# A scatter stage with a halved first block, padding from another queue, earlier loads and smaller bias rows

## The edit

The first block is cut into two of 512 rows; the loops over blocks are unrolled. x of the first block is loaded ahead of the constants, and x of block k + 2 is asked for as soon as block k is normalized, before the waits for block k's slots. The zero rows behind each queue are written by SyncE as 128 whole rows from the first free one, by ordinary DMAs, and the queues have 128 rows more room. The matmuls of the bias vector move behind the first block's transposes. The bias vectors are copied to HBM 8 times each (`R = 8`), not 128 times, by one DMA instead of eight; each of the 32 table loads fills 8 partitions for all 16 heads, where before one filled 128 partitions for one head.

```diff
+R = 8
-QCAP = B * S
+QCAP = B * S + P
...
+        BLOCKS = [(0, 0, T // 2), (0, T // 2, T // 2)] + [(b, 0, T) for b in range(1, B)]
...
         def _(sp):
...
+            load(0)
+            for dst, name in ((ident, "ident"), (wr, "wr"), (lowerf, "lower"),
                               (rev, "rev"), (eoff, "eoff"), (fone, "fone")):
                 sp.dma_start(dst[:], cst[name]).then_inc(cst_loaded, 16)
             sp.dma_start(rel[0:NBUCKET, :], cst["rel"]).then_inc(cst_loaded, 16)
...
-            load(0, 0)
-            load(1, 1)
+            load(1)
...
+            sp.wait_ge(f_stored, 16)
+            sp.dma_start(frow_dram, fvec_dram.unsqueeze(1).to_broadcast([2 * H, R, NREL])).then_inc(f_stored, 16)
...
-                share = 2 * H // B
-                sp.dma_start(frow_dram[bass.ds(blk * share, share)],
-                             fvec_dram[bass.ds(blk * share, share), :].unsqueeze(1).to_broadcast([share, P, NREL])
-                             ).then_inc(f_stored, 16)
-
-            sp.wait_ge(f_stored, 16)
-            with sp.Fori(0, B // 2 - 1) as i:
-                for j in range(2):
-                    blk = i * 2 + j
-                    store(blk, j)
-                    sp.wait_ge(xn_ready, blk * T + T)
-                    load(blk + 2, j)
-                    for_later(blk)
...
+            for k in range(NBLK):
+                if k + 2 < NBLK:
+                    sp.wait_ge(xn_ready, TILE0[k + 1])
+                    load(k + 2)
+                store(k)
+                if k >= 1:
+                    for_later(k - 1)
+            sp.wait_ge(pad_ready, 1)
+            for e in range(E):
+                row = nc.sync.value_load(padi[0:1, e:e + 1], min_val=0, max_val=DUMMY - P)
+                sp.dma_start(xs[bass.ds(row, P), :], zero[:]).then_inc(pad_done, 16)
...
         def _(pool):
...
-            pool.wait_ge(zero_ready, 1)
-            pool.wait_ge(pad_ready, 1)
-            for e in range(E):
-                nc.gpsimd.indirect_dma_start(
-                    xs[:, :], bass.IndirectOffsetOnAxis(ap=padi[:, e:e + 1], axis=0),
-                    zero[:], None, bounds_check=NROW - 1, oob_is_err=False).then_inc(pad_done, 16)
...
         def _(v):
...
+                if k == 0:
+                    v.wait_ge(cst_loaded, CST)
+                    V.tensor_copy(lower[:], lowerf[:]).then_inc(lower_ready, 1)
+                    v.wait_ge(f_psum, 1)
+                    V.tensor_copy(fsb[:], ps[0:H, 4:6, 0:NREL]).then_inc(f_ready, 1)
+                if k + 1 < NBLK:
+                    norms(k + 1)
...
         def _(pe):
...
+                if b == 0:
+                    M.matmul(ps[0:H, 4, 0:NREL], rel[:], fone[:, 0, :], start=True, stop=True)
+                    M.matmul(ps[0:H, 5, 0:NREL], rel[:], fone[:, 1, :], start=True, stop=True).then_inc(f_psum, 1)
...
-            def load_tables(h):
-
-                sp.dma_start(bias[:, bass.ds(h, 1), :].rearrange("p o r -> p (o r)"),
-                             skewed[bass.ds(2 * h, 1), :, 0:WB].rearrange("o p r -> (o p) r")
-                             ).then_inc(att["loaded"], 16)
-                sp.dma_start(biasT[:, bass.ds(h + 1, 1), :].rearrange("p o r -> p (o r)"),
-                             skewed[bass.ds(2 * h + 1, 1), :, 0:2 * P].rearrange("o p r -> (o p) r")
-                             ).then_inc(att["loaded"], 16)
+            def skewed(c, a, width):
+
+                return bass.AP(tensor=frow_dram.tensor, offset=c * R * NREL + P - 1 - a * R,
+                               ap=[[NREL - 1, R], [2 * R * NREL, H], [1, width]])
+
+            def load_tables(a):
+
+                at = slice(a * R, a * R + R)
+                sp.dma_start(bias[at, :, :], skewed(0, a, WB)).then_inc(att["loaded"], 16)
+                sp.dma_start(biasT[at, 1:, :], skewed(1, a, 2 * P)).then_inc(att["loaded"], 16)
...
-    frow_dram = nc.dram_tensor("bias_rows", [2 * H, P, NREL], F32, kind="Internal").ap()
+    frow_dram = nc.dram_tensor("bias_rows", [2 * H, R, NREL], F32, kind="Internal").ap()
```

More of the change, by code:

```diff
@@ L114, in phase_a @@
         cnti = sb("cnti", [P, E], I32)
-        pcol = sb("pcol", [P, 1])
         padend = sb("padend", [P, E])
         padf = sb("padf", [P, E])
-        padg = sb("padg", [P, E])
-        padi = sb("padi", [P, E], U32)
+        padi = sb("padi", [1, E], I32)
         tiles = sb("tiles", [1, E])
@@ L150, in phase_a @@
         pad_done = sem("pad_done")
+        lower_ready = sem("lower_ready")
         f_psum = sem("f_psum")
@@ L156, in phase_a, with past_tiles @@
         CST = 16 * 7
-        def pairs(eng, body):
-            for j in range(2):
[L161 to L166, removed]
+        BLOCKS = [(0, 0, T // 2), (0, T // 2, T // 2)] + [(b, 0, T) for b in range(1, B)]
+        NBLK = len(BLOCKS)
+        TILE0 = [sum(nt for _, _, nt in BLOCKS[:k]) for k in range(NBLK)]
+        def past_tiles(k):
+            return sum(nt for _, _, nt in BLOCKS[k % 2:k:2])
         block = ctx.enter_context(nc.Block())
@@ L171, in _, with load, store @@
         def _(sp):
-            for dst, name in ((wr, "wr"), (ident, "ident"), (lowerf, "lower"),
+            def load(k):
+                b, t0, nt = BLOCKS[k]
+                rows = slice(b * S + t0 * P, b * S + (t0 + nt) * P)
+                sp.dma_start(xb[:, k % 2, 0:nt], x[rows, :].rearrange("(t p) d -> p t d", p=P)
+                             ).then_inc(x_loaded[k % 2], 16)
+            def store(k):
+                b, t0, nt = BLOCKS[k]
+                j = k % 2
+                sp.wait_ge(xT_ready, (TILE0[k] + nt) // 2)
+                sp.dma_start(xT_dram[b, :, :, t0 * P:(t0 + nt) * P], xT[:, j, :, 0:nt * P]).then_inc(xT_stored[j], 16)
+                sp.wait_ge(slot_ready, k + 1)
+                sp.dma_start(slots_dram[b].rearrange("p (c t) -> p c t", c=2)[:, :, t0:t0 + nt],
+                             slot[:, j].rearrange("p (c t) -> p c t", c=2)[:, :, 0:nt]).then_inc(slot_stored[j], 16)
+                sp.dma_start(dl_dram[b, :, t0:t0 + nt], dl[:, j, 0:nt]).then_inc(slot_stored[j], 16)
+            load(0)
+            for dst, name in ((ident, "ident"), (wr, "wr"), (lowerf, "lower"),
                               (rev, "rev"), (eoff, "eoff"), (fone, "fone")):
@@ L198, in _ @@
                 sp.dma_start(xs[DUMMY + e * P:DUMMY + (e + 1) * P, :], zero[:]).then_inc(dummy_done, 16)
+            sp.wait_ge(f_stored, 16)
+            sp.dma_start(frow_dram, fvec_dram.unsqueeze(1).to_broadcast([2 * H, R, NREL])).then_inc(f_stored, 16)
             def for_later(blk):
-                sp.dma_start(ffn["wgu"][:, bass.ds(blk, 1)], cst["wgu"][:, bass.ds(blk, 1)]).then_inc(ffn["loaded"], 16)
-                sp.dma_start(ffn["wd"][:, bass.ds(blk, 1)], cst["wd"][:, bass.ds(blk, 1)]).then_inc(ffn["loaded"], 16)
@@ L217, in _ @@
-            for j in range(2):
[L218 to L223, removed]
+                sp.dma_start(ffn["wgu"][:, blk:blk + 1], cst["wgu"][:, blk:blk + 1]).then_inc(ffn["loaded"], 16)
+                sp.dma_start(ffn["wd"][:, blk:blk + 1], cst["wd"][:, blk:blk + 1]).then_inc(ffn["loaded"], 16)
@@ new lines, in _ @@
+            for k in range(NBLK):
[9 more added lines that the diff above has]
+                sp.dma_start(xs[bass.ds(row, P), :], zero[:]).then_inc(pad_done, 16)
+            for j in range(2):
+                sp.wait_ge(xT_stored[j], 16 * ((NBLK + 1 - j) // 2))
+                sp.wait_ge(slot_stored[j], 32 * ((NBLK + 1 - j) // 2))
@@ L224, in _ @@
+            sp.wait_ge(f_stored, 32)
             sp.wait_ge(dummy_done, 16 * E)
+            sp.wait_ge(pad_done, 16 * E)
         @block.gpsimd
@@ L228, in _ @@
             nc.gpsimd.memset(zero[:], 0.0).then_inc(zero_ready, 1)
-            nc.gpsimd.iota(pcol[:], [[0, 1]], channel_multiplier=1,
-                           allow_small_or_imprecise_dtypes=True).then_inc(iota_ready, 1)
             nc.gpsimd.iota(tnum[:], [[1, NX]], channel_multiplier=0,
                            allow_small_or_imprecise_dtypes=True).then_inc(iota_ready, 1)
-            def scatter(blk, j):
-                pool.wait_ge(xn_ready, blk * T + T)
-                pool.wait_ge(slot_ready, blk + 1)
+            for k, (_, _, nt) in enumerate(BLOCKS):
+                pool.wait_ge(xn_ready, TILE0[k] + nt)
+                pool.wait_ge(slot_ready, k + 1)
@@ L237, in scatter @@
                 pool.sem_inc(ppassed, 1)
                 for c in range(2):
-                    for t in range(T):
+                    for t in range(nt):
                         nc.gpsimd.indirect_dma_start(
[L241 to L246, removed]
@@ L248, in _ @@
-            pool.wait_ge(zero_ready, 1)
-            pool.wait_ge(pad_ready, 1)
-            for e in range(E):
-                nc.gpsimd.indirect_dma_start(
-                    xs[:, :], bass.IndirectOffsetOnAxis(ap=padi[:, e:e + 1], axis=0),
-                    zero[:], None, bounds_check=NROW - 1, oob_is_err=False).then_inc(pad_done, 16)
```

(197 more changed lines are left out.)

## The computation

```python
xn = _layernorm(x, axis=-1)
s = attention(xn, Wq, Wk, Wv, Wo, rel_emb)   # bias = rel_emb[bucket(key - query)]
logits = xn.reshape(-1, 256) @ router_weight.T
top_v, top_i = top_k(softmax(logits), 2)     # renormalized to sum 1
f = sum over the two experts e: w_e * (silu(gate_e) * up_e) @ down_e.T
out = x + s * silu(f)
```

## Where the time went without the edit

| | us |
|---|---|
| median of 3 executions | 2028.69 |
| lowest, highest | 2026.32, 2035.04 |
| the profiled execution, its time | 2034.09 |
| the profiled execution, its span | 2032.3 |
| busy in the span: TensorE matmul | 1737.0 (85%) |
| busy in the span: VectorE | 1494.8 (74%) |
| busy in the span: ScalarE | 1056.9 (52%) |
| busy in the span: GpSimd | 893.4 (44%) |

### One profiled run, no edit

One profiled execution on the slowest core, in us unless ns is written; L12 is line 12 of the kernel. 1 busy time (PEld: TensorE's weight loads), 2 busy tenths in 40 slices (PEclk: granted clock), 3 DMA queues, 4 the chain that ended last, 5 costly groups with the idle time before them and its releaser, 6 DMA issues.

```text
span 2032.3 us, 34416 instructions
## 1 busy us (share of the span) xinstructions
PE 1737.0 (85%) x10133; PEld 928.2 (46%) x10133; DVE 1494.8 (74%) x4709; ACT 1056.9 (52%) x2307; POOL 893.4 (44%) x886
## 2 busy tenths in 40 slices
PE   4342499999999998999899889989988998998888
PEld 3342256666666444444444444444443444443267
DVE  5555133333356789899989989998998899899756
ACT  1010133333342466666676677667667766676642
POOL 2777500000121266556556655655665566565200
PEclk9555799999999999999999999999999999999889
DMA  5676333332244333363454345344434534353479
GB/s 181 251 268 224 121 105 105 108 108 89 79 100 94 73 75 69 62 101 54 74 91 67 64 84 83 54 95 67 70 59 89 80 57 90 66 77 69 124 229 352
DMA packets 191739, 218.91 MB, mean 108 GB/s; under 512 B 60567, under 2 KB 154010, under 8 KB 189516
## 3 DMA queue, kind: packets, MB, share of 16 engines
q1 hardware_dynamic: 178892, 182.68, 40.3%
q0 software_dynamic: 12672, 34.10, 5.1%
HBM read 95.70 MB, written 76.69 MB: 85 GB/s over the span
## 4 chain that ended last, share of the span: by engine, by line
PE 58%; DVE 18%; ACT 5%; issue 4%; DMA 2%; SPq 1%; DVEq 0%; ACTq 0%
PE c_ps L1024 11%; PE c_ps L976 11%; PE c_ps L963 9%; PE c_ps L924 8%; PE c_ps L942 7%; DVE c_ps L1163 6%; DVE c_ps L1193 6%; PE c_ps L1042 5%; ACT at_prob L1305 5%; DVE c_mp L1168 3%; PE c_ps L1092 2%; DVE c_mp L1163 2%; PE c_ps L932 2%; PE c_ps L1016 1%; PE c_ps L1034 1%
## 5 line engine op out<-in xcount | busy, mean ns | idle before, releaser
L1305 ACT ACTIVATE at_prob<-c_ps 128x512 f32<-128x512 f32 (+2 forms) x1248 | 646.8, 567 | 233.7 <-DVE c_ps L1193 210.1
L1193 DVE TENSOR_TENSOR c_ps<-c_ps,att_bias 128x240 f32<-128x240 f32 (+2 forms) x896 | 381.4, 439 | 111.2 <-PE c_ps L963 99.8
L1163 DVE CUSTOM_DVE_ANT_1 c_ps<-c_ps,att_biasT 128x512 f32<-128x512 f32 x600 | 409.4, 709 | 12.0 <-PE c_ps L942 9.2
L976 PE MATMUL c_ps<-at_prob,c_vst 128*32 128x512 f32 (+3 forms) x3072 | 329.3, 501 | 45.6 <-ACT at_prob L1305 43.9
L963 PE MATMUL c_ps<-at_qst,at_kst 99*128 99x512 bf16 (+3 forms) x1152 | 328.8, 339 | 29.3 <-ACT at_prob L1305 20.2
L942 PE MATMUL c_ps<-at_kst,at_qst 96*128 96x512 bf16 (+3 forms) x1152 | 304.3, 332 | 11.5 <-DVE c_mp L1163 10.7
L1024 PE MATMUL c_ps<-ffn_wgu,ffn_xT 128*128 x544 | 259.6, 600 | 3.1 <-ACT ffn_xT L1346 2.2
L1412 POOL TENSOR_TENSOR c_ra<-c_qkf,att_cos 128x512 f32<-128x512 f32 x64 | 81.4, 1273 | 399.1 <-ACT c_qkf L1279 399.0
L1219 DVE SCALAR_TENSOR_TENSOR ffn_th<-ffn_th,c_ps 128x256 f32<-128x256 f32 x136 | 57.3, 421 | 256.1 <-ACT ffn_th L1352 256.1
L963 PEld LDWEIGHTS c_ps<-at_qst,at_kst 99*128 99x128 bf16 x1152 | 100.9, 98 | 299.2 <-ACT at_prob L1305 166.4
L1168 DVE TENSOR_REDUCE c_mp<-c_ps 128x1 f32<-128x384 f32 (+3 forms) x352 | 217.7, 634 | 0.0
(11 more groups left out here) (146 smaller groups left out, 2417.4 us busy)
## 6 DMA issues: line engine op xcount, KB each, us to landing
at_qst<-c_part SPq DMA_DIRECT2D x144, 128.0 KB, 4.4
at_kst<-c_part SPq DMA_DIRECT2D x144, 128.0 KB, 5.8
ffn_x<-queue_x SPq DMA_DIRECT2D x136, 128.0 KB, 2.0
tiles_y<-ffn_y SPq DMA_DIRECT2D x136, 128.0 KB, 1.7
at_xb<-in_x SPq DMA_DIRECT2D x8, 1024.0 KB, 6.3
xT<-a_xT SPq DMA_DIRECT2D x8, 1024.0 KB, 12.0
att_xT<-xT SPq DMA_DIRECT2D x8, 1024.0 KB, 5.5
gate<-at_z SPq DMA_DIRECT2D x32, 256.0 KB, 2.4
```

What stands on the lines that cost most here:

```text
L976: ins = M.matmul(o_ps[32 * h:32 * h + 32, c0:c1], vst[:, g, kt, h, :], prob[:, (kt * G + h) % PS, c0 - kt * P:c1 - kt * P], start=(kt == 0 ...
L1163: ins = V.tensor_tensor_reduce(out=scores, in0=scores, in1=table, scale=1.0, scalar=LOWEST, op0=ALU.add, op1=ALU.max, accum_out=out[:, h, ...
L1193: V.tensor_tensor(near, near, bias[:, j * G + h:j * G + h + per, 0:w], ALU.add).then_inc(biased, 1)
L1305: nc.scalar.activation(prob[:, at:at + per, c:e], st_ps[q % NS][:, 0:per * (e - c)].rearrange("p (h k) -> p h k", h=per), ACT.Exp).then_in ...
```

## A guess before measuring

It took GpSimd's indirect stores to bound the scatter stage and TensorE the next, unchanged one. Padding (minus 10.3 us), start (minus 7.7) and gaps (no change) summed to minus 18 us: 2010.5 us, range 2002 to 2020.

## On the chip

Slower: a run takes 2.5% more time than it did.

The changed kernel took 2081.62 us (median of 4, 2077.95 to 2083.34) against 2029.11 us for the kernel before on the same occasion: a ratio of 1.025, 95% interval 1.0228 to 1.0272. It is 52.5 us slower. The profiled span grew by 48.5 us, from 2032.3 to 2080.8 us.

What follows compares the result with a forecast made beforehand.

Steps and rivals of the forecast that it cites:

- lie under TensorE's tiles: Expert tiles: the bias tables' loads into 8 partitions each were said to be hidden under TensorE's work, costing no time.
- the strongest way to the other side: Expert tiles: table loads delay tiles' loads by over 1.3 us at 16 places, about 2031 us; no chance of its own.
- The padding: End of scatter stage: padding stores leave GpSimd, SyncE writes them behind the last scatters: minus 10.3 us.
- The start: Start of scatter stage: x first and smaller blocks bring the first scatter from 34.68 to about 27 us: minus 7.7 us.
- The gaps between GpSimd's blocks: Scatter stage: waits of about 4 and 6.5 us while the pipe fills, in all 11 us as before: no change.
- The smaller tables: Smaller bias tables were said to save DMA traffic but no time on the scatter stage's path; no size given.

## Afterwards

### Why the prediction was wrong

The prediction was 2010.5 us, 18 us faster; the change made the kernel 52.5 us slower (2081.6 us against 2029.1).

**The step that failed** was that the bias tables' loads into 8 partitions each "lie under TensorE's tiles", which put their cost at nothing and gave no row for it. They do not lie there. An expert tile's rows are asked for only some 3 us before TensorE needs them (issued at 312.38 us in one round, and TensorE stood from about 315.4), because SyncE issues that load after a store that itself waits for an earlier tile. Behind a pair of table loads into 8 neighbouring partitions the tile's load took 4.7 to 6.3 us instead of 2.0, at all 16 places, and TensorE stood still; in 10 of 15 rounds its granted clock then fell. A round of four tiles went from 12.30 to 16.14 us, and there are 16. The main cause of the slower time is therefore the shape of the table loads. With the old tables put back alone and the rest of the change kept, the kernel came from 2081.6 to 2024.4 us. With the 8 partitions of a load set 4 apart and nothing else of the change altered it took 2031.1 us: the loss comes from the 8 partitions being neighbours, not from their number alone and not from the small source. With 16 neighbouring partitions and half the heads a load it took 2028.8 us. The DMA engines show the same without TensorE's wait: over 15 rounds with the same bytes, the share of busy engines times the length of the rounds was 92 us with 8 neighbours, 80 with 16, 65 with 8 partitions 4 apart, and 66 before the change.

The Trainium skill's page "SBUF — State Buffer", section "Door 1: The DMA port swizzle", says that four neighbouring partitions share one of 16 DMA ports; worked out from that rule, as an estimate, 8 neighbours reach two ports, 8 partitions 4 apart reach eight, and 16 neighbours reach four. By that rule 8 neighbours should be held up most, then 16 neighbours, and 8 partitions 4 apart least. The engines' busy times above come in that order, 92, 80 and 65 us; the rounds, 16.14, 12.45 and 13.06 us, do so only in that 8 neighbours are far behind. For the 13.06 us there is another cost: with the partitions 4 apart SyncE took 0.73 us to issue such a load, against 0.37 us for 8 neighbours, so the tile's load was asked for later. No run here counts ports themselves; whether the narrow place is the entrance to those partitions or the way the engines share them stays open.

The prediction did name a hold-up of the tiles' loads as the strongest way to the other side, but priced it at the least that would undo the gain: 1.3 us at each of 16 places, about 2031 us. That time lies within 0.5% of the kernel before, to which it gave 0.10; to a slower one it gave 0.03. The tile's load was held up by 2.7 to 4.3 us, and a round grew by 3.84 us. The nearest row, the table load of the kernel before, lands in 2.2 us and left TensorE idle for 1.7 us in 15 rounds, but it is a load into 128 partitions, and the change made another shape of it.

**The padding** off GpSimd's path, priced at 10.3 us: right. SyncE issued it between 182.73 and 190.85 us, while the scatters ran to 206.5; from the start of the last scatter to the opening of the next stage it is now 4.2 us, where it was 15.0.

**The start**, first scatter at about 27 us: right, 26.64.

**The gaps between GpSimd's blocks**, 11 us as before: too low in the profiled execution. Beyond the usual 0.30 us they sum to some 16 us: 4.7 and 5.7 while the pipe fills, near the 4 and 6.5 that were said, and then 2.7 and 4.5 us further on. So the next stage opened 14.2 us earlier, not 18. The two late gaps need not belong to the change: in the kernel with the partitions 4 apart, whose scatter stage is the same program, the gaps after the first two are 1.05, 0.93, 0.78 and 2.22 us, and the next stage opened at 206.67 us, 17.2 us earlier than before the change. What made the late gaps stays open.

**The smaller tables** save DMA traffic, but "not time on this path": wrong in the scatter stage, as far as single executions show. With the 128 copies back, the next stage opened at 218.6 us; with 8 copies at 209.7 and 206.7, and with 16 at 211.3. So most of what the stage gained came with the very part that lost 57 us later. Without it, the rest of the change opens the next stage 5.3 us earlier than before, and the whole took 2024.4 us against 2030.5, a difference that its interval (ratio 0.994 to 1.0001) doesn't set clear of nothing.

### What to carry to other kernels

When a change turns a load that fills 128 partitions into loads that fill a few neighbouring ones, the bytes and the number of loads say little: price it as a new shape, and look at which load stands next in the same queue and how long before its use it is issued. Here a transfer off the critical path cost time through the one behind it. If few rows must be loaded at once, take partitions apart from each other, or more partitions and fewer elements: 8 partitions 4 apart gave back 3.08 of the 3.84 us that a round had lost, 16 neighbours for half the heads 3.69. Neither made the kernel measurably faster than before the change (ratios 1.0015 and 0.9986).

### What the runs showed of the hardware

Busy DMA engines need not be moving much. In one microsecond with loads into 8 neighbouring partitions under way, 0.57 of the engines were busy at 54 GB/s; with the partitions 4 apart, 0.42 at 124 GB/s. Over 15 rounds of four expert tiles, each round with one pair of such loads, it was 0.38 at 82 GB/s against 0.33 at 101.

A wait of TensorE could cost twice. In one round it was busy for 0.08, 0.26 and 0.59 of three successive microseconds, and the granted clock of the next was 0.53, that is mostly the lower of its two levels (1.2 and 2.4 GHz). This did not follow upon every such wait: from 268.9 us on it was busy for 0.84, 0.00, 0.44 and 0.61 of four successive microseconds, and the clock stayed at 1.00. Over the 15 rounds the same matmul records took 23.9 us longer, beside the 33.7 us of added waiting. The clock is not all of that: its mean of 0.92 over 242.1 us is worth at most 0.08 x 242.1 = 19 us (an estimate), and with the partitions 4 apart, where TensorE idled 8.6 us in those rounds and the granted clock stayed at 1.00, the records took 4.6 us longer than before the change.

A DMA whose partitions stand 4 apart took SyncE 0.73 us to issue, against 0.37 us for 8 neighbours.
